# A first stage with more buffers in flight, a pseudo-inverse in two groups of blocks, and two steps of the attention exchanged

## The edit

- First stage: four buffers for x in place of two, three for the modulated weights, two for squares, root, reciprocal and the sum's PSUM bank. Modulation and squares go from VectorE to ScalarE. TensorE sums the squares of the next batch entry ahead of the product of this one. The sums over 8 tokens are made for each batch entry in this stage, in place of one pass in the next. The weights of the next stage are loaded ahead of XT.
- Pseudo-inverse: the four blocks go in two groups of two, each with its own banks and semaphores, their products in turn. The subtraction from 7 reads PSUM and not the copy in SBUF; a copy of z into r is left out; the attn3 product's scaling goes behind the first step of the first round. At the end each pair's outputs are evicted by themselves, and the projection begins with the first.
- Attention, TensorE's order: the second group of scores goes ahead of the turned outputs.

```diff
--- before.py
+++ after.py
@@ -56,14 +56,15 @@
                 pool.wait_ge(s,2)
 
 
-def dense_stage(nc, XT, HT, x, xT, condT, wT_in, h0T, loads):
+def dense_stage(nc, XT, HT, x, xT, condT, wT_in, h0T, lm, loads):
 
     with ExitStack() as ctx:
         sb=lambda n,s,d=F32: ctx.enter_context(nc.sbuf_tensor("mod_"+n,s,d))
         sem=ctx.enter_context(semaphores(nc,"mod_"))
-        W=sb("W",[P,2,D]); xn=sb("xn",[P,2,2,2*D]); wy=sb("wy",[P,2,2,D]); sq=sb("sq",[P,2,D]); rt=sb("rt",[P,D]); dn=sb("dn",[P,D]); eps=sb("eps",[P,1]); ones=sb("ones",[P,P]); ysc=sb("ysc",[P,2,NB])
-        ps_n=ctx.enter_context(nc.psum_tensor("mod_ps_n",[P,512],F32)); ps_d=ctx.enter_context(nc.psum_tensor("mod_ps_d",[P,2,2,512],F32))
-        x_in=[sem(f"x_in{i}") for i in range(2)]; w_in,h_in,xt_in,rest_in,const,yscaled,modded,squared,summed,rooted,inverted,mixed,kept=[sem(n) for n in "w_in,h_in,xt_in,rest_in,const,yscaled,modded,squared,summed,rooted,inverted,mixed,kept".split(",")]
+        XB=4; WB=3
+        W=sb("W",[P,2,D]); xn=sb("xn",[P,XB,2,2*D]); wy=sb("wy",[P,WB,2,D]); sq=sb("sq",[P,2,2,D]); rt=sb("rt",[P,2,D]); dn=sb("dn",[P,2,D]); eps=sb("eps",[P,1]); ones=sb("ones",[P,P]); ysc=sb("ysc",[P,2,NB])
+        ps_n=ctx.enter_context(nc.psum_tensor("mod_ps_n",[P,2,512],F32)); ps_d=ctx.enter_context(nc.psum_tensor("mod_ps_d",[P,2,2,512],F32))
+        x_in=[sem(f"x_in{i}") for i in range(XB)]; w_in,h_in,xt_in,rest_in,const,yscaled,modded,squared,summed,rooted,inverted,mixed,kept,meaned=[sem(n) for n in "w_in,h_in,xt_in,rest_in,const,yscaled,modded,squared,summed,rooted,inverted,mixed,kept,meaned".split(",")]
         block=ctx.enter_context(nc.Block())
         @block.sync
         def _(sp):
@@ -71,10 +72,10 @@
             sp.dma_start(h0T[:,:,:],condT).then_inc(h_in,16)
             sp.dma_start(W[:,:,:],wT_in.rearrange("(k p) o -> p k o",p=P)).then_inc(w_in,16)
             for b in range(NB):
-                if b>=2: sp.wait_ge(mixed,b-1)
-                sp.dma_start(xn[:,b%2],x[b].rearrange("(k i h) f -> i k (h f)",k=2,h=2)).then_inc(x_in[b%2],16)
+                if b>=XB: sp.wait_ge(mixed,b-XB+1)
+                sp.dma_start(xn[:,b%XB],x[b].rearrange("(k i h) f -> i k (h f)",k=2,h=2)).then_inc(x_in[b%XB],16)
+            for dst,src in loads: sp.dma_start(dst,src).then_inc(rest_in,16)
             sp.dma_start(XT[:,:,:,:],xT).then_inc(xt_in,16)
-            for dst,src in loads: sp.dma_start(dst,src).then_inc(rest_in,16)
             sp.wait_ge(xt_in,16); sp.wait_ge(rest_in,16*len(loads))
         @block.gpsimd
         def _(pool):
@@ -82,45 +83,58 @@
             nc.gpsimd.memset(eps[:,:],1e-8).then_inc(const,1)
         @block.vector
         def _(dve):
-            dve.wait_ge(h_in,16); dve.wait_ge(w_in,16)
+            dve.wait_ge(h_in,16)
             nc.vector.tensor_scalar(ysc[:,:,:],h0T[:,:,:],D**-0.5,None,ALU.mult).then_inc(yscaled,1)
-            dve.wait_ge(yscaled,1)
+            def landmarks(b):
+                dve.wait_ge(kept,b+1)
+                for k in range(2): i=nc.vector.tensor_reduce(out=lm[:,k,b*LMK:(b+1)*LMK],in_=HT[:,k,b,:].rearrange("p (m g) -> p m g",g=GROUP),axis=X_AX,op=ALU.add)
+                i.then_inc(meaned,1)
             for b in range(NB):
-                if b>=2: dve.wait_ge(mixed,b-1)
-                for k in range(2): nc.vector.tensor_scalar(wy[:,b%2,k],W[:,k],ysc[:,k,b:b+1],None,ALU.mult).then_inc(modded,1)
-                dve.wait_ge(modded,2*b+2); dve.wait_ge(summed,b)
-                nc.vector.tensor_tensor(sq[:,:,:],wy[:,b%2],wy[:,b%2],ALU.mult).then_inc(squared,1)
                 dve.wait_ge(rooted,b+1)
-                nc.vector.reciprocal(dn[:,:],rt[:,:]).then_inc(inverted,1)
+                if b>=2: dve.wait_ge(kept,b-1)
+                nc.vector.reciprocal(dn[:,b%2],rt[:,b%2]).then_inc(inverted,1)
+                if b: landmarks(b-1)
                 dve.wait_ge(mixed,b+1); dve.wait_ge(inverted,b+1)
                 for k in range(2):
                     for h in range(2):
-                        i=nc.vector.tensor_tensor(HT[:,k,b,h:T:2],ps_d[:,b%2,k,h*D:(h+1)*D],dn[:,:],ALU.mult)
+                        i=nc.vector.tensor_tensor(HT[:,k,b,h:T:2],ps_d[:,b%2,k,h*D:(h+1)*D],dn[:,b%2],ALU.mult)
                 i.then_inc(kept,1)
+            landmarks(NB-1)
         @block.scalar
         def _(act):
-            act.wait_ge(const,2)
+            act.wait_ge(const,2); act.wait_ge(yscaled,1); act.wait_ge(w_in,16)
+            def modulate(b):
+                if b>=WB: act.wait_ge(mixed,b-WB+1)
+                for k in range(2): nc.scalar.activation(wy[:,b%WB,k],W[:,k],ACT.Copy,scale=ysc[:,k,b:b+1]).then_inc(modded,1)
+                act.wait_ge(modded,2*b+2)
+                if b>=2: act.wait_ge(summed,b-1)
+                nc.scalar.activation(sq[:,b%2],wy[:,b%WB],ACT.Square).then_inc(squared,1)
+            modulate(0)
             for b in range(NB):
+                if b+1<NB: modulate(b+1)
                 act.wait_ge(summed,b+1)
-                if b: act.wait_ge(inverted,b)
-                nc.scalar.activation(rt[:,:],ps_n[:,0:D],ACT.Sqrt,bias=eps[:,0:1]).then_inc(rooted,1)
+                if b>=2: act.wait_ge(inverted,b-1)
+                nc.scalar.activation(rt[:,b%2],ps_n[:,b%2,0:D],ACT.Sqrt,bias=eps[:,0:1]).then_inc(rooted,1)
         @block.tensor
         def _(pe):
             pe.wait_ge(const,2)
+            def sums(b):
+                pe.wait_ge(squared,b+1)
+                if b>=2: pe.wait_ge(rooted,b-1)
+                for k in range(2): i=nc.tensor.matmul(ps_n[:,b%2,0:D],ones[:,:],sq[:,b%2,k],start=(k==0),stop=(k==1))
+                i.then_inc(summed,1)
+            sums(0)
             for b in range(NB):
-                pe.wait_ge(squared,b+1)
-                if b: pe.wait_ge(rooted,b)
-                for k in range(2): i=nc.tensor.matmul(ps_n[:,0:D],ones[:,:],sq[:,k],start=(k==0),stop=(k==1))
-                i.then_inc(summed,1)
-                pe.wait_ge(x_in[b%2],16*(b//2+1))
+                if b+1<NB: sums(b+1)
+                pe.wait_ge(x_in[b%XB],16*(b//XB+1))
                 if b>=2: pe.wait_ge(kept,b-1)
                 for f in range(2):
                     for h in range(2):
-                        for k in range(2): i=nc.tensor.matmul(ps_d[:,b%2,f,h*D:(h+1)*D],xn[:,b%2,k,h*D+f*P:h*D+(f+1)*P],wy[:,b%2,k],start=(k==0),stop=(k==1))
+                        for k in range(2): i=nc.tensor.matmul(ps_d[:,b%2,f,h*D:(h+1)*D],xn[:,b%XB,k,h*D+f*P:h*D+(f+1)*P],wy[:,b%WB,k],start=(k==0),stop=(k==1))
                 i.then_inc(mixed,1)
...
-            lm=sb1("mean",[P,2,NB*LMK]); qbd=sb1("qbd",[P,LP,NB,P]); kl=sb1("kl",[P,LP,NB*LMK]); klbd=sb1("klbd",[P,LP,P])
+            qbd=sb1("qbd",[P,LP,NB,P]); kl=sb1("kl",[P,LP,NB*LMK]); klbd=sb1("klbd",[P,LP,P])
...
-                for k in range(2): i=nc.vector.tensor_reduce(out=lm[:,k,:],in_=HT[:,k,:,:].rearrange("p b (m g) -> p (b m) g",g=GROUP),axis=X_AX,op=ALU.add)
-                step(i)
...
-            dv,ac,st=[sem2(n) for n in ("dv","ac","st")]
-            idl=ident[:,:].rearrange("p (a n) -> p a n",a=1).broadcast_to([P,LP,P])
-            f=lambda a: a.rearrange("p j n -> p (j n)")
-            g=lambda a: a.rearrange("p (j n) -> p j n",j=LP)
+            HP=LP//2; HW=HP*P
+            made=[sem2(f"made{g}") for g in range(2)]; y_made=[sem2(f"y_made{g}") for g in range(2)]; copied=[sem2(f"copied{g}") for g in range(2)]; product=[sem2(f"product{g}") for g in range(2)]
+            turned,weighted,t1_made,inverse_out,t2_made,values_out,o_copied,projected=[sem2(n) for n in "turned,weighted,t1_made,inverse_out,t2_made,values_out,o_copied,projected".split(",")]
+            idl=ident[:,:].rearrange("p (a n) -> p a n",a=1).broadcast_to([P,HP,P])
+            def bank(g,i): return (ps[i][:,0:HW],po[:,i,0:HW])[g]
+            def half(x,g): return x[:,g*HP:(g+1)*HP].rearrange("p j n -> p (j n)")
+            def pairs(x,g): return x[:,g*HP:(g+1)*HP]
+            def by_pair(x): return x.rearrange("p (j n) -> p j n",j=HP)
             block=c2.enter_context(nc.Block())
 
             @block.tensor
             def _(pe):
-                def prod(dst,l,rr):
-                    for j in range(LP): i=nc.tensor.matmul(dst[:,j*P:(j+1)*P],l[:,j],rr[:,j],start=True,stop=True)
-                    i.then_inc(st,1)
-                for j in range(LP): i=nc.tensor.transpose(ps[0][:,j*P:(j+1)*P],A2b[:,j],ident[:,:])
-                i.then_inc(st,1)
+                def prod(g,i,l,rr):
+                    for j in range(HP): last=nc.tensor.matmul(bank(g,i)[:,j*P:(j+1)*P],l[:,g*HP+j],rr[:,g*HP+j],start=True,stop=True)
+                    last.then_inc(product[g],1)
+                for g in range(2):
+                    for j in range(HP): i=nc.tensor.transpose(bank(g,0)[:,j*P:(j+1)*P],A2b[:,g*HP+j],ident[:,:])
+                    i.then_inc(turned,1)
                 for j in range(LP):
```

(134 more changed lines are left out.)

## What the kernel has to compute

```python
# first stage: w = weight * y[b] * D**-0.5 ; HT[b] = x[b] @ (w / sqrt(sum(w*w) + 1e-8))
# landmarks: means of 8 neighbouring tokens, 64 of them for each batch entry
def moore_penrose_pinv(x, iters):          # iters = 6
    I = jnp.eye(x.shape[-1], dtype=x.dtype)
    abs_x = jnp.abs(x)
    scale = jnp.max(abs_x.sum(-1)) * jnp.max(abs_x.sum(-2))
    z = jnp.swapaxes(x, -1, -2) / scale
    for _ in range(iters):
        xz = x @ z
        z = 0.25 * z @ (13 * I - xz @ (15 * I - xz @ (7 * I - xz)))
    return z
...
out = attn1 @ (attn2_inv @ (attn3 @ v))    # 8 heads of 64, 64 landmarks, 512 tokens
```

## Where the time went without the edit

| what | value |
|---|---|
| median of 3 runs | 3933.85 us (3928.24 to 3935.72) |
| the profiled execution: its own time, its span | 3967.7 us, 3965.9 us |
| TensorE busy (weight loads beside it) | 3271.5 us, 82% (2430.6 us, 61%) |
| VectorE, ScalarE, GpSimd busy | 57%, 42%, 30% |
| first stage, VectorE, mean of one: reciprocal, product into HT (4 for each entry) | 1.753, 0.35 us (11.3/32) |
| rounds of the iteration: first product of the first, product behind the last | 183.8, 248.9 us |
| 182 to 249 us, TensorE busy, granted clock | 44.77 of 67 us, 0.77 |
| 2280 to 3190 us, TensorE, VectorE, ScalarE busy | 892.94, 754.20, 497.39 of 910 us |

### Its profile

The page is one execution under the profiler, slowest core; times in us unless marked ns, Lnnn a source line. Parts: engine busy times, 40 slices in busy tenths (PEclk is TensorE's granted clock), DMA queues, the critical chain, the costliest instruction groups (busy, mean ns, idle before and its releaser), DMA issues. The chain is left out here.

```text
span 3965.9 us, 141533 instructions
## 1 busy us (share of the span) xinstructions
PE 3271.5 (82%) x57906; PEld 2430.6 (61%) x57906; DVE 2279.5 (57%) x6747; ACT 1680.1 (42%) x5120; POOL 1190.6 (30%) x1524
## 2 busy tenths in 40 slices
PE   6667749888888889659986899999999979999571
PEld 4455448888888888525532465665655657777451
DVE  4437754444444444458866788888888945555223
ACT  0119723333333333237753455555555534444221
POOL 0012330000000000023320555555555554444342
PEclk8779955555555555579998999999999965555786
DMA  4001010000000000011101000000000011000335
GB/s 120 8 24 52 23 42 14 24 14 24 14 24 14 24 14 14 16 33 24 24 0 50 2 2 2 2 2 2 2 2 2 2 55 35 31 29 31 101 102 167
DMA packets 112959, 115.83 MB, mean 29 GB/s; under 512 B 55040, under 2 KB 96457, under 8 KB 112370
## 3 DMA queue, kind: packets, MB, share of 16 engines
q1 hardware_dynamic: 104674, 87.36, 7.8%
q0 software_dynamic: 7824, 21.46, 1.5%
HBM read 79.65 MB, written 29.13 MB: 27 GB/s over the span
## 5 line engine op out<-in xcount | busy, mean ns | idle before, releaser
L649 PE MATMUL banks<-hp,whp 128*128 128x8 f16 x24576 | 741.9, 168 | 118.3 <-DVE hp L716 118.3
L649 PEld LDWEIGHTS banks<-hp,whp 128*128 128x128 f16 x24576 | 698.1, 104 | 179.2 <-DVE hp L716 170.3
L682 ACT ACTIVATE ig<-banks 128x32 f32<-128x32 f32 x512 | 101.3, 198 | 578.3 <-PE banks L649 578.3
L711 DVE SCALAR_TENSOR_TENSOR carry<-ig 128x16 f32<-128x16 f32 x512 | 91.9, 180 | 426.2 <-ACT ig L682 426.2
L1054 ACT ACTIVATE att_PH<-att_stp 128x1024 f16<-128x1024 f32 (+3 forms) x258 | 183.6, 712 | 349.9 <-PE att_stp L856 348.7
L619 POOL COPY HT<-hist 128x128 f32 x64 | 21.3, 407 | 987.8 <-DVE hp L721 987.8
L1702 PE MATMUL rnn_banks<-rnn_hp,rnn_whp 128*128 128x8 f16 x6144 | 285.6, 171 | 38.6 <-ACT rnn_hp L1760 15.9
L1702 PEld LDWEIGHTS rnn_banks<-rnn_hp,rnn_whp 128*128 128x128 f16 x6144 | 247.6, 107 | 106.1 <-ACT rnn_hp L1760 75.5
L1113 POOL TENSOR_TENSOR att_QK<-att_rot,att_QK 128x512 f16<-128x512 f32 x133 | 183.0, 1376 | 291.2 <-ACT att_QK L1046 291.2
L627 PE MATMUL banks<-xs,wxp 128*128 128x64 f16 x3168 | 264.8, 241 | 0.0
L956 DVE TENSOR_REDUCE att_mx<-att_sp 128x2 f32<-128x264 f32 (+3 forms) x263 | 210.9, 823 | 29.6 <-PE att_sp L832 29.6
(11 more groups left out here) (580 smaller groups left out, 7830.7 us busy)
## 6 DMA issues: line engine op xcount, KB each, us to landing
gen_w<-in_L_cond_W_dram SPq DMA_DIRECT2D x32, 512.0 KB
exp_xt<-expert_rows_scratch SPq DMA_DIRECT2D x80, 129.0 KB
edge_cb<-cols_scratch SPq DMA_DIRECT2D x16, 512.0 KB, 3.7
XT<-expert_found_scratch SPq DMA_DIRECT2D x16, 512.0 KB, 5.1
mod_xn<-in_x_dram SPq DMA_DIRECT2D x8, 512.0 KB
XT<-in_xT_dram SPq DMA_DIRECT2D x1, 4096.0 KB
out_dram<-exp_ob SPq DMA_DIRECT2D x64, 64.0 KB, 2.2
attw_st<-in_L_attn_w_qkvT_dram SPq DMA_DIRECT2D x6, 512.0 KB
```

Source lines behind the costliest of these rows:

```text
L649: last=nc.tensor.matmul(out, whp[:,wpart,k,col:col+128], hp[:,k,hpart], start=False,stop=True,skip_group_check=True)
```

## Forecast, written ahead of the run

The prediction took the kernel for a chain of stages, with TensorE and VectorE waiting on each other in the two changed ones: 3934 - 27 (first stage) - 28 (rounds 24, their surroundings 4) = 3879 us, range 3856 to 3900.

## On the chip

Run time went down by 1.8%.

The changed kernel took 3859.68 us (median of four, 3859.3 to 3865.7) against 3933.54 us before on the same chip: ratio 0.9818, interval 0.9801 to 0.9835, 73.9 us less. The forecast was 3879 us, so the change brought about 19 us more than forecast. The execution profiled before took 3967.7 us, 34 us more than its median, and the traces differ by 3965.9 - 3857.7 = 108.2 us. In them the first product behind the attention stands 74.2 us earlier (3204.2 and 3130.0 us) and the last turned product of the expert stage 104.5 us earlier (3884.5 and 3780.0 us); no code was changed between the two. What the last stages show is therefore spread between executions, and only the two changed stages are compared.

What follows compares the result with a forecast made beforehand.

Steps and rivals of the forecast that it cites:

- Stages add up: Whole kernel: a chain of stages, so what a stage saves comes off the end; 27 and 28 us together.
- First stage as a pipeline: First stage: pace falls from 7.35 to about 4.7 us per batch, TensorE's work; seven batches give 18 us.
- The sums over 8 tokens, forecast 7.5 us plus 2 us of warmer projections: 8.74 us reduction shrinks to about 1.1 us behind the last batch, 7.5 us; TensorE starting projections warmer, perhaps 2 us.
- The loads would land by 50 us: First stage: loads of XT and weights start earlier and should land by 50 us, as the stage ends.
- The rounds, forecast 24 us: Pseudo-inverse: two half-groups cut a round from 10.85 to 6.85 us, 6.6 where the clock holds; six rounds give 24 us.
- Start and end of that half, forecast 4 us: Around the six rounds: no copy of z, outputs evicted per pair and projection behind them give 4 us more.
- The attention, forecast 0: Attention: VectorE takes the second scores group only behind both rotations, so an earlier product counts 0 for 64 slots.
- The feared loss of 1 us for each slot: Attention: moved scores wait, late turned output delays next values 1 us in 64 slots, plus 64 us: 3943 us; slower 0.03.

## Afterwards

### Why the prediction was right in direction and in range, and 19 us short

The main cause: the kernel is a chain of stages, and in two of them TensorE and VectorE took turns. With their work overlapped, and TensorE's clock higher for it, the kernel took 73.9 us less (3933.54 to 3859.68 us; ratio 0.9818, 0.9801 to 0.9835). By the traces the first stage shrank by 31.0 us (a batch entry took 4.32 us once the pipeline ran, in place of 7.34 to 9.12 us), the six rounds of the pseudo-inverse by 28.2 us (65.1 to 36.85 us), and the start and end of the rounds' half by 7.6 us. On another chip, the changed kernel with the attention's old order took 3860.25 us, and with the old second half of the Nystrom stage instead 3896.97 us, 36.7 us more and still 32.3 us less than before (3929.24 us). So the first stage is worth about 32 us there and the second half about 37 us, 69.0 us together. The other 4.9 us of the 73.9 is not assigned: it is of the size by which medians differ from chip to chip (the kernel before took 3929.24 to 3933.54 us). Which part of the first stage's change (buffers, modulation on ScalarE, sums of squares ahead) brought how much was not run by itself. Of the 19 us that the forecast fell short, the traces show 12.4: 4.6 in the first stage and the projections, 4.2 in the rounds, 3.6 at their start and end.

- **Stages add up.** The forecast took what each stage saves off the end. It held to within some 5 us: nothing was given back later, but putting the old second half back cost 36.7 us in the kernel's time, where the half itself differs by 35.8 us against the trace of before and by 29.6 us against that kernel's own trace. The rest lies in stages with the same code.
- **First stage as a pipeline, forecast 18 us from seven batch entries at 2.6 us each: the term that was mis-sized most.** The forecast read one batch entry of 7.35 us as the pace of all. From the first entry's product to the eighth's, the trace of before has 65.89 - 9.33 = 56.6 us, 8.1 us for each, since three of the seven steps took over 9 us: products there ran at a lower clock (5.30 to 5.39 us in place of 3.62 us). After, the pace was 4.32 us and not 4.7, at a granted clock of 1.00 over the stage (0.95 before), and the same seven steps took 42.59 - 12.24 = 30.4 us (the eighth product begins at 42.59 us, in the middle of the row of 32 at 39.14 us). That is 26.2 us for seven. The first product came 2.9 us later (12.24 and 9.33 us), which the forecast had left out: 1.2 us because ScalarE first loads a table and modulates (the first sum of squares starts at 8.70 and had started at 7.50 us), 1.7 us because TensorE now sums the second entry's squares ahead of it. So 23.3 us are left.
- **The sums over 8 tokens, forecast 7.5 us plus 2 us of warmer projections.** With the sums back in one pass the projections came 8.0 us later in the profiled execution, though the medians differ by 15 us, from one chip to another; what the others lost is open. From the eighth product's start to the projections it took 16.2 us before and 8.6 us after, 7.7 us less. The projections were hardly warmer: the first set took 9.11 us and had taken 10.03 us, and the whole stretch to the first transpose fell by 0.6 us. In all the first stage and this stretch gave 31.6 us for a forecast of 27.
- **The loads would land by 50 us.** They did: in the changed kernel DMA ran at 426 GB/s from 46 to 48 us and at 66 GB/s from 48 to 50 us, and the next stage's first product started at 51.16 us.
- **The rounds, forecast 24 us.** The forecast gave a round 6.6 us at full clock and 6.85 us for a clock that does not quite hold. It measured 5.88 us, and six rounds gave 28.2 us. Most of the miss is in two steps of the round that were priced too high: the first took 1.55 us for a forecast of 1.9, the last 1.79 for 2.2; the two between took 1.32 and 1.22 for 1.25 each. The other 0.25 us of each round is the clock, which held at 1.00. The forecast took it for a property of the stretch (granted 0.77 before, so something below 1 after); the runs showed that it follows the schedule. With the idle time of the old rounds filled by needless products, the clock rose to 1.00 and the rounds took 53.75 us, in place of 65.1 us in the execution of before and 61.4 us in the one of the same kernel unfilled; that kernel's time fell by 11.2 us. So of the 28.2 us some 17 us are not clock (some 15 of them the two groups, by an estimate from a run with one group) and 11 us are clock; against the other execution, with its 61.4 us, the clock is worth 8 us.
- **Start and end of that half, forecast 4 us.** Measured 2.6 + 5.0 = 7.6 us. The forecast named the dropped copy, the eviction by pairs and the projection behind them. It left out the scaling of the attn3 product (1.13 us), which moved behind the first step of the first round; the projection at the end, which ran at a higher clock, 7.2 us where it had taken 8.9 (197.33 to 204.50, and 261.86 to 270.80 us); and the eviction of the result in two parts, the first beside the projection (1.5 us from the end of the projection to the next stage, and 2.6 before).
- **The attention, forecast 0.** With the old order back the kernel took 3860.25 us, and the scores products span 983.1 us in both traces. The reason given held too: in the slot looked at, the second scores group came 0.6 us earlier, and VectorE took it behind its rotation as before. The idle time put down to the maxima shrank by 11 us, all idle time ahead of these products by 3.4 us, and the slots were no shorter. The feared loss of 1 us for each slot did not come.

The Trainium skill, TensorE: Matmul & The Clock Gate, section "Part 1: The HAM clock gate", says that "the default state is throttled, and activity releases the throttle". The six rounds of this case agree: granted 0.76 and 0.83 in two executions of the old order with idle gaps between its products, 1.00 over the same rounds with the gaps filled.

### What to carry to other kernels

Where two engines take turns, split the work in two groups with their own banks, and look at the granted clock as well: closing the gaps also brought TensorE's clock up, worth 8 to 11 us here. Read a pace from all passes of a loop, first to last, and not from one; the slow ones are part of what the change removes. The idle time that a profile puts down to one wait can fall by 11 us while the idle time itself falls by 3.4 us and the stage by nothing, as it did here; only the length of the stage counts.

### What the runs showed of the hardware

TensorE's clock dropped without any long gap. In the rounds of before no idle time of TensorE exceeded 1.58 us, and the granted clock was 0.76; with one group of four blocks and gaps of 0.78 and 1.47 us it was 0.60; with the gaps down to 0.18 and 0.46 us it was 1.00. The gaps alone do not settle it: the same rounds of the old order ran at 0.76 in one execution (65.1 us) and at 0.83 in another (61.4 us), and in the latter two rounds in a row ran at 1.00 with gaps of 0.85 to 1.58 us. More work on TensorE made the kernel faster by 11.2 us (3896.97 to 3885.74 us, with no overlap of the single runs), and a round filled with it was as long as an unfilled one at full clock, 8.76 us.
